# Batch weights of a gated cross-attention kernel: from TensorE products to a row copied by DMA to all partitions

**Trace summary.** How to read it: one execution, slowest core, us unless ns; L and a number is a source line. 1 busy time by engine, 2 the same in 40 slices (tenths; PEclk the granted TensorE clock), 3 DMA queues, 4 the chain that set the end, 5 groups by cost and what they waited for, 6 DMA issues and landing times.

```text
span 436.2 us, 7657 instructions
## 1 busy us (share of the span) xinstructions
PE 400.9 (92%) x2248; PEld 331.7 (76%) x2248; DVE 292.3 (67%) x965; ACT 214.7 (49%) x628; POOL 232.9 (53%) x311
## 2 busy tenths in 40 slices
PE   3697789989999989999999999999999979999976
PEld 1576578868888778788787888888878868888865
DVE  1556686686777673767867586677876584766544
ACT  2444555545555534555455555555555445553331
POOL 1312335555746545574754586574854466574763
PEclk9998999999999979999999999999999999999989
DMA  6953322333333221333232332333223322100000
GB/s 161 307 180 99 97 71 74 104 94 98 103 106 98 88 76 48 97 105 104 71 92 84 91 101 80 99 105 104 78 84 98 94 66 83 59 23 25 23 26 25
DMA packets 30361, 39.48 MB, mean 91 GB/s; under 512 B 4080, under 2 KB 26320, under 8 KB 30320
## 3 DMA queue, kind: packets, MB, share of 16 engines
q1 hardware_dynamic: 30320, 38.98, 29.8%
HBM read 31.63 MB, written 3.67 MB: 81 GB/s over the span
## 4 chain that ended last, share of the span: by engine, by line
PE 57%; DVE 25%; issue 7%; ACT 6%; POOL 3%; DMA 1%; SPq 1%; ACTq 0%; POOLq 0%; DVEq 0%
PE bank_m L355 28%; PE bank_q L355 6%; PE bank_s L389 6%; PE bank_q L422 4%; DVE x L650 3%; DVE wp L695 3%; PE bank_s L464 2%; PE bank_r L434 2%; PE bank_r L455 2%; PE bank_t L412 2%; PE bank_t L441 2%; ACT batt L500 2%; DVE nmax L627 2%; DVE h L640 2%; DVE f L671 1%
## 5 line engine op out<-in xcount | busy, mean ns | idle before, releaser
L481 ACT ACTIVATE o_act<-bank_m,w 128x256 f32<-128x256 f32 x162 | 67.4, 466 | 66.2 <-PE bank_m L355 66.1
L355 PE MATMUL bank_m<-wexp_hi,hT_hi 128*128 128x512 f32 x224 | 95.0, 424 | 0.0
L355 PE MATMUL bank_m<-wexp_hi,hT_lo 128*128 128x512 f32 x224 | 90.2, 402 | 0.0
L355 PE MATMUL bank_m<-wexp_lo,hT_hi 128*128 128x512 f32 x224 | 89.8, 401 | 0.0
L740 POOL TENSOR_TENSOR o_pair<-o_act 128x512 f32<-128x512 f32 x27 | 34.7, 1285 | 39.6 <-ACT o_act L481 39.3
L389 PE MATMUL bank_s<-cT,qT 128*112 128x375 f32 x128 | 49.2, 509 | 5.0 <-ACT qT L527 2.8
L430 PEld LDWEIGHTS bank_h<-aT,c_in 125*128 125x128 f32 x384 | 50.2, 200 | 2.9 <-ACT aT L496 0.8
L355 PEld LDWEIGHTS bank_m<-wexp_lo,hT_hi 128*128 128x128 f32 x224 | 43.1, 192 | 10.4
L430 PE MATMUL bank_h<-aT,c_in 125*128 125x112 f32 x384 | 50.0, 282 | 0.3 <-ACT aT L496 0.3
L731 POOL TENSOR_TENSOR hq_lo<-hq,hq_hi 128x224 fp32r<-128x224 f32 x32 | 23.6, 736 | 48.1 <-ACT hq_hi L511 48.1
L355 PEld LDWEIGHTS bank_m<-wexp_hi,hT_hi 128*128 128x128 f32 x224 | 43.3, 193 | 6.7
(11 more groups left out here) (92 smaller groups left out, 883.6 us busy)
## 6 DMA issues: line engine op xcount, KB each, us to landing
cT<-in_ctx_t SPq DMA_DIRECT2D x32, 375.0 KB, 3.2
c_in<-in_ctx SPq DMA_DIRECT2D x32, 375.0 KB
x_in<-in_x SPq DMA_DIRECT2D x32, 112.0 KB, 2.2
out_x<-xt SPq DMA_DIRECT2D x28, 128.0 KB, 3.2
wexp<-in_L_ffn_We SPq DMA_DIRECT2D x2, 1024.0 KB, 13.7
wqv<-in_L_xattn_W_qv SPq DMA_DIRECT2D x1, 1024.0 KB, 7.8
xt<-x SPq DMA_DIRECT2D x8, 112.0 KB, 2.2
xt<-x SPq DMA_DIRECT2D x8, 96.0 KB, 2.1
```

The lines of the kernel that those rows point to most:

```text
L355: mm = pe.matmul(dst, lhs[a], rhs[b], start=first and n == 0, stop=last and n == 2)
L481: ins = act.activation(o_act[t % 2][:, 2 * (u - 1) + j, :], bank_m[n % 2][:, j * D:(j + 1) * D], ACT.Copy, scale=w8[:, t, 2 * u + j:2 * u ...
```

**Old kernel.**

- median of 3 runs: 436.18 us (433.4 to 436.7)
- the profiled execution: time / span: 438.32 us / 436.2 us
- mean granted TensorE clock: 0.979
- PE busy: 400.9 us (92%)
- DVE busy: 292.3 us (67%)
- POOL busy: 232.9 us (53%)
- ACT busy: 214.7 us (49%)
- DMA, mean: 91 GB/s

**Computes.**

```python
e = layernorm(x)                                        # encoder_hc
Sim = (e @ w1)[:, :, None] + (ctx @ w2)[:, None, :] + einsum('bid,bjd->bij', e * w3, ctx) + b_sim
A = softmax(Sim, axis=2)
hq_hat = einsum('bij,bjd->bid', A, ctx)
Batt = softmax(max(Sim, axis=2), axis=1)                # one row of 112 weights per batch
hc_bar = einsum('bi,bid->bd', Batt, e)                  # hc: 256 values per batch
feats = concatenate([e, hq_hat, e * hq_hat, e * hc_bar], axis=-1)
x = x + tanh(g_xattn) * (feats @ W_qv + b_qv)
h = layernorm(x)
gate = softmax(h @ Wg); top_w, top_idx = the two largest, normalised
x = x + tanh(g_ffn) * sum over the two of top_w * (h @ We[top_idx])
```

**Modification.** The row batt is scaled on VectorE to batt_n, and SyncE issues a DMA that copies this row to all 128 partitions (bb). hc is formed on VectorE from eT and bb by a multiply with a sum, and together with wp it stands later in VectorE's order, after the gate's and the statistics' instructions. The TensorE products for the column and for hc, with ScalarE's copy of the column, are gone. hq no longer has a copy in SBUF: f and hq_lo are computed by VectorE from PSUM, and f_hi is a ScalarE copy. The loads of the expert weights are issued in pieces in steps 0 to 2, in place of ahead of step 0. Several waits follow the new readers.

```diff
-            for k in range(KD):
-                sp.dma_start(wexp[:, k, :, :], w_exp[:, k * P:(k + 1) * P, :].rearrange("e q n -> q e n")).then_inc(s_wexp, 16)
...
+                if has(s):
+                    sp.wait_ge(s_batt_n, s + 1)
+                    wait(sp, s_hc, s - 1)
+                    sp.dma_start(bb[s % 2][:, :], batt_n[s % 2][0:1, :].unsqueeze(1).to_broadcast([1, P, L])).then_inc(s_bb[s % 2], 16)
+                for u in {0: (0,), 1: (1,), 2: (2, 3)}.get(s, ()):
+                    load_wexp(u)
                 slot(s, 0)
...
@@ tensor
-                    wait(pe, s_hc, s)
+                    wait(pe, s_batt, s)
                     pe.transpose(bank_r[0:1, 0:L], m[:, s:s + 1], ident[0:L, 0:L]).then_inc(s_mT_tr, 1)
...
-                    wait(pe, s_hq_hi, s)
+                    wait(pe, s_hq_lo, s)
...
-                    pe.wait_ge(s_batt_rinv, s + 1)
-                    pe.matmul(bank_r[0:L, M_COL:M_COL + 1], batt[0:1, :], batt_rinv[0:1, s:s + 1],
-                              start=True, stop=True).then_inc(s_col_mm, 1)
...
                 slot(s, 1)
-                if has(s):
-                    pe.wait_ge(s_col, s + 1)
-                    for k in range(KD):
-                        mm = pe.matmul(bank_r[:, HC_COL + k:HC_COL + k + 1], e[s % 3][:, k * P:(k + 1) * P],
-                                       batt_col[:, s:s + 1], start=True, stop=True)
-                    mm.then_inc(s_hc_mm, 1)
...
@@ scalar
                     act.wait_ge(s_av, s + 1)
-                    wait(act, s_f, s)
-                    wait(act, s_hq_lo, s)
-                    act.copy(hq[:, :, :], bank_h[:, 0:KD * L].rearrange("q (k l) -> q k l", k=KD)).then_inc(s_hq, 1)
-                    act.wait_ge(s_col_mm, s + 1)
-                    act.copy(batt_col[:, s:s + 1], bank_r[0:L, M_COL:M_COL + 1]).then_inc(s_col, 1)
                     wait(act, s_qv, s)
                     act.copy(hq_hi[:, :, :], bank_h[:, 0:KD * L].rearrange("q (k l) -> q k l", k=KD)).then_inc(s_hq_hi, 1)
...
                     ins.then_inc(s_qT, 1)
+                if has(s):
+                    act.wait_ge(s_f, s + 1)
+                    wait(act, s_qv, s)
+                    act.copy(f_hi[:, :, :], f[:, :, :]).then_inc(s_f_hi, 1)
                 slot(s, 1)
...
-                    wait(act, s_hc_mm, b - 2)
+                    wait(act, s_eT_tr, b - 2)
...
-                    act.wait_ge(s_wexp, 16 * KD)
+                    act.wait_ge(s_wexp[u], 16 * KD)
...
@@ vector
                     dve.reciprocal(batt_rinv[0:1, s:s + 1], batt_sum[0:1, s:s + 1]).then_inc(s_batt_rinv, 1)
+                    dve.wait_ge(s_batt_rinv, s + 1)
+                    dve.tensor_scalar(batt_n[s % 2][0:1, :], batt[0:1, :], batt_rinv[0:1, s:s + 1], None,
+                                      ALU.mult).then_inc(s_batt_n, 1)
...
-                    dve.wait_ge(s_hq, s + 1)
+                    dve.wait_ge(s_hq_hi, s + 1)
                     wait(dve, s_f_lo, s)
-                    dve.tensor_tensor(f[:, :, :], eT[s % 2][:, :, :], hq[:, :, :], ALU.mult).then_inc(s_f, 1)
-                if has(s):
-                    dve.wait_ge(s_f, s + 1)
+                    hq = bank_h[:, 0:KD * L].rearrange("q (k l) -> q k l", k=KD)
+                    dve.tensor_tensor(f[:, :, :], eT[s % 2][:, :, :], hq, ALU.mult).then_inc(s_f, 1)
                     wait(dve, s_qv, s)
-                    dve.tensor_copy(f_hi[:, :, :], f[:, :, :]).then_inc(s_f_hi, 1)
+                    dve.tensor_tensor(hq_lo[:, :, :], hq, hq_hi[:, :, :].bitcast(F32), ALU.subtract).then_inc(s_hq_lo, 1)
...
-                if has(s):
-                    dve.wait_ge(s_hc_mm, s + 1)
-                    dve.tensor_copy(hc[:, s, :], bank_r[:, HC_COL:HC_COL + KD]).then_inc(s_hc, 1)
...
                 slot(s, 2)
+                if has(s):
+                    dve.wait_ge(s_bb[s % 2], 16 * (s // 2 + 1))
+                    for k in range(KD):
+                        ins = dve.tensor_tensor_reduce(hc_junk[:, k, :], eT[s % 2][:, k, :], bb[s % 2][:, :], 1.0, 0.0,
+                                                       ALU.mult, ALU.add, hc[:, s, k:k + 1])
+                    ins.then_inc(s_hc, 1)
+                    dve.wait_ge(s_hc, s + 1)
+                    ...  # wp from hc, as before, moved here from ahead of gate_top and stats_tile
...
@@ gpsimd
-                if has(s):
-                    pool.wait_ge(s_hq_hi, s + 1)
-                    pool.wait_ge(s_hq, s + 1)
-                    low(hq_lo[:, :, :], hq[:, :, :], hq_hi[:, :, :], s_hq_lo)
```

More of the change, by code:

```diff
@@ L139, in gated_cross_attention_moe @@
         batt_rinv = sb("batt_rinv", [1, B])
-        batt_col = sb("batt_col", [L, B])
+        batt_n = [sb(f"batt_n{p}", [1, L]) for p in range(2)]
+        bb = [sb(f"bb{p}", [P, L]) for p in range(2)]
+        hc_junk = sb("hc_junk", [P, KD, L])
         hc = sb("hc", [P, B, KD])
-        hq = sb("hq", [P, KD, L])
         hq_hi = sb("hq_hi", [P, KD, L], F32R)
@@ L185, in gated_cross_attention_moe @@
         bank_m = [bank("bank_m0"), bank("bank_m1")]
-        M_COL, HC_COL = 128, 136
         s_small = sem("s_small")
@@ L190, in gated_cross_attention_moe @@
         s_wqv = sem("s_wqv")
-        s_wexp = sem("s_wexp")
+        s_wexp = [sem(f"s_wexp{u}") for u in range(UNITS)]
         s_x = [sem(f"s_xin{p}") for p in range(4)]
@@ L227, in gated_cross_attention_moe @@
         s_batt_rinv = sem("s_batt_rinv")
-        s_col_mm = sem("s_col_mm")
-        s_col = sem("s_col")
-        s_hc_mm = sem("s_hc_mm")
+        s_batt_n = sem("s_batt_n")
+        s_bb = [sem(f"s_bb{p}") for p in range(2)]
         s_hc = sem("s_hc")
         s_av = sem("s_av")
-        s_hq = sem("s_hq")
         s_hq_hi = sem("s_hq_hi")
@@ L287, in load_cT, with load_wexp @@
                 sp.dma_start(cT[b % 2][:, :, :], ctx_kv_t[b, :, :].rearrange("(k q) j -> q k j", q=P)).then_inc(s_cT[b % 2], 16)
+            def load_wexp(u):
+                for k in range(KD):
+                    sp.dma_start(wexp[:, k, 2 * u:2 * u + 2, :],
+                                 w_exp[2 * u:2 * u + 2, k * P:(k + 1) * P, :].rearrange("e q n -> q e n")).then_inc(s_wexp[u], 16)
             rows = out.rearrange("b l d -> (b l) d")
@@ L498, in _ @@
                     act.wait_ge(s_m_nmax, s + 1)
-                    wait(act, s_col_mm, s)
+                    wait(act, s_batt_n, s)
                     act.activation(batt[0:1, :], bank_r[0:1, 0:L], ACT.Exp, bias=m_nmax[0:1, s:s + 1],
@@ L688, in _ @@
                     dve.max_index(top_idx[:, t, :], top[:, t, :], bank_s[:, 0:E]).then_inc(s_idx, 1)
-                if has(s):
+                if s in group_end_steps:
+                    if t == 0:
+                        dve.wait_ge(s_iota, 1)
+                    dve.wait_ge(s_idx, t + 1)
+                    gate_top(group_end_steps[s])
+                if s + 1 in front and s < B:
+                    stats_tile(front[s + 1])
+                slot(s, 2)
+                if has(s):
+                    dve.wait_ge(s_bb[s % 2], 16 * (s // 2 + 1))
+                    for k in range(KD):
+                        ins = dve.tensor_tensor_reduce(hc_junk[:, k, :], eT[s % 2][:, k, :], bb[s % 2][:, :], 1.0, 0.0,
+                                                       ALU.mult, ALU.add, hc[:, s, k:k + 1])
+                    ins.then_inc(s_hc, 1)
                     dve.wait_ge(s_hc, s + 1)
@@ L697, in _ @@
                     ins.then_inc(s_wp, 1)
[L698 to L705, removed]
                 slot(s, 3)
```

**Predicted.** The prediction took TensorE, busy 92% of the span, as the bound. Sixteen steps at 1.2 us and sixteen at 0.3 us gave 24 us, 21 after losses at the start and last stage: 415 us, range 403 to 431.

**After the run.**

| | before | after |
|---|---|---|
| median | 434.79 us (433.4 to 436.7) | 440.41 us (439.09 to 443.37) |
| span of the profiled execution | 436.2 us | 439.5 us |
| PE busy | 400.9 us (92%) | 379.1 us (86%) |
| DVE busy | 292.3 us (67%) | 297.8 us (68%) |
| POOL busy | 232.9 us (53%) | 209.8 us (48%) |

The account below looks back on a forecast made before the run.

Parts of the forecast that it names:

- The copy through DMA should be hidden: Row copy to the partitions: batt done at 210.0, a small load lands in 2.2 us, so no time was charged.
- hc is wanted only after hot and stats: In VectorE's order: hc is needed only after hot and stats, leaving the copy time to land; no separate size.
- The strongest way to the other side: Row behind larger loads, or wp last on VectorE, delays nmax 1 to 2 us a step: near 445 us; slower 0.08.
- TensorE's removed work and wait: In each of 32 TensorE steps, column and hc products and batt_rinv wait go: 1.2 us or 0.3, 24 us, 21 net.
- VectorE's own sum hardly changes: On VectorE each step: f, f_hi, hc copy out, 1.64 us; f, low half, hc passes, one-partition product in, 1.65 us.

**Why the prediction was wrong.**

The prediction was 415 us, a gain of 5%, with a chance of 0.08 for a kernel slower by over 1%. The kernel became slower by 1.3%.

**The main cause: the copy of the row through DMA is not hidden. It takes 4.0 us, and VectorE waits for it in its fixed order ahead of nmax, the row maximum that starts the next batch's softmax.** With the same instructions and DMAs and only that wait avoided, by reading the row of the batch before, the kernel took 423.2 us in place of 440.4. With hc and wp moved behind nmax and the work kept, it took 422.9 us. The first two agree that 17 us of the 440 are this wait. In the other direction, with a row of 1,024 bytes in place of 448, the landing went from 4.0 to 6.5 us and the kernel took 519.6 us, on average 2.5 us more a step; VectorE's wait for the copy grew by 63 us, the span by 75.5.

Step by step:

- *"The copy through DMA should be hidden ... a small load lands in 2.2 us."* This is the step that failed. 2.2 us was the landing of the x_in and xt rows, 112 packets that go to or come from as many partitions. The copy is 128 packets, all from one partition, and it landed in 4.0 us (3.7 to 4.8). It was not late for what shares its queue: the last copy of the run, with no other DMA issued while it ran, took 3.8 us. The Trainium skill's page "DMA: Bandwidth & Descriptors" (section "Anatomy of one DMA") fits the time as about 2.0 us plus bytes over 436,000 per us for DMAs issued by GpSimd; these are issued by SyncE, and if the fit is carried over, 56 KB would be an estimated 2.1 us. The xt copies of 112 KB agree, at 2.2 us; the copy of the row does not, and the measurement decides. The copy could also not be issued as soon as batt was done, but only when VectorE had scaled it, 1.6 us behind the start of x in the turn looked at (236.93 to 238.57).
- *"hc is wanted only after hot and stats."* This holds in the steps that form hot, the gate's selection weights, where VectorE is busy until then. But hot is formed only in steps that close a group of tiles, 14 of the 32 that copy a row. In 17 of the 32, all but one of them without hot, VectorE had done all that stands ahead of hc and idled until the row landed, for up to 3.1 us and 21.6 us in all.
- *The strongest way to the other side, a late row or a late wp that holds up nmax, near 445 us.* This is what happened in the main, at 440 us, with two differences. The row was not late behind larger loads of its queue, which are issued behind it, but slow in itself; and the late place of wp alone costs nothing (last point below). The prediction named the path and gave a slower kernel 0.08; the time of an x_in load had been taken for that of a copy that nothing in the trace resembled.
- *TensorE's removed work and wait, 24 us gross, 21 net.* Right in kind, but 13 us is all that was measured. TensorE's busy time fell by 21.8 us. Removing the products alone from the kernel before, with hc a constant, gained 13.3 us, with VectorE's copy 0.33 us a step dearer in that run. The whole change without the landing wait also gained 13 us (423 against 436.6). The wait for batt_rinv, taken as 0.54 us from one step, was 6.2 us in the whole run, in 9 waits; and part of the freed time came back as other waits of TensorE, as that for the gate's bank, from 2.3 to 9.6 us, when the products alone were removed. So even with the copy hidden the kernel would have stood 8 us above the 415 forecast.
- *VectorE's own sum hardly changes, 1.64 us out and 1.65 in.* Mis-sized. By mean durations 1.50 went out (0.80, 0.54, 0.15) and 2.13 came in (0.385, 0.383, 0.27 and 1.09 for hc). The multiply-and-sum passes took 465 ns each on average, where 263 is their shortest, and f_hi had been priced by one instruction of 0.69 us, its mean being 0.54. The sum on the page rose by only 5.5 us, as wp, h and others became shorter (wp from 752 to 699 ns).
- *f and hq.* The part of the change that forms f and hq_lo on VectorE from PSUM and f_hi on ScalarE, put alone into the kernel before, left the time where it was (ratio 0.9991), with VectorE relieved by 19 us and GpSimd by 26.
- The late place of wp costs nothing by itself: with TensorE's products kept and wp moved to that place the ratio was 0.9969 [0.9928, 1.001]. It costs only together with a result that comes late.

The account: 13 us won by removing products, 17 us lost to the landing, a net loss near 4 us, against 5.6 us measured. The 13 us count from 436.6 us, where the kernel before stood beside these runs, and the 5.6 us from 434.8. What the expert weights' loads in pieces cost or give was not measured alone; they are in all three of these kernels and so inside the 13 us.

**What to carry to other kernels.**

When a product on the busiest engine is replaced by a DMA round trip, draw the loop that it closes: here DMA issue, landing, hc, wp, nmax, softmax, product, x, 13.2 us with 1.6 us of TensorE in it. An engine's order is fixed, so a wait for a slow result also holds everything behind it; put the reader behind the instruction that starts the next iteration's chain (here that made 440.4 us into 422.9, and turned a loss into a gain of 3%). Price a DMA by a row of the same shape of access, not by its bytes, and if none is in the trace, give the range room for twice the figure (here it was 4.0 us for 2.2).

**What the runs showed of the hardware.**

- A copy of one partition's row to 128 partitions gets dearer with the bytes read from that partition. Its packets of 448 bytes took 137 ns on average in the DMA records (the other packets of 1,024 bytes 50 ns); with the row at 1,024 bytes, packets at the slow end took 465 ns (the 90th percentile of all packets of that size in that run, where the copy's are 23%). 73,728 bytes more (128 times 576) added 2.5 us to the landing, an estimate of 29 GB/s out of one partition, while the 16 engines moved up to 400 GB/s in single slices of the changed kernel's trace. The xt copies, 112 packets of 1,024 bytes between as many partitions, landed in 2.2 us in both runs. The Trainium skill's page "DMA: Bandwidth & Descriptors" (section "Specifications") says that transfers under 512 bytes miss line rate because of a read-modify-write. That rule does not explain the 4.0 us: the row of 1,024 bytes is above the limit, and its packets took longer still. That the one partition is the limit fits both runs; this same copy from a source spread over partitions was not tried.
- A load issued behind such a copy on the same queue is held up with it: x_in landed in 2.2 us before, in 3.8 behind the copy of the 448-byte row, in 6.3 behind that of the 1,024-byte row.
- The same VectorE product with one operand from PSUM in place of SBUF took 385 ns in place of 804, and a copy of two columns took 153 ns from PSUM and 487 ns from SBUF. The PSUM times hardly vary (370 to 390 ns, 145 to 160 ns), while the SBUF times run from 391 to 1,356 ns and from 154 to 701 ns: at its shortest the SBUF form costs about the same. GpSimd is busy for half of the span in these kernels; that it is GpSimd which stretches the SBUF times was not tested.
- TensorE's mean granted clock was 0.979 before, 0.971 after the change, and 0.919 with the longest landing, where TensorE was busy 78% of the span. At 0.50 (1.2 GHz) the product of wp took 1.72 us, at full clock 0.88, and as it lies in the loop that cost came on top of the wait.
